# First attention's values with the queries on the partitions, by half rows of the array

## The chip, the cores and the metric

One core of a Trainium2 chip runs the whole program. The metric is the device time in microseconds (us), as the median of several executions. A profiled execution of the kernel before stands beside them; its trace gives every row in this document. Engines are named as the profile does: PE is TensorE (PEld its weight loads), ACT ScalarE, DVE VectorE, POOL GpSimd, SP SyncE.

## The reference

Six blocks in a row act on x of shape (2, 64, 256), all in fp32: a cross attention to a context of (2, 1024, 256), a block with a scan and a small MLP, a mixture of experts, a second cross attention, a gated attention and a second mixture of experts. The change is in the first cross attention. `latent` is the normed x, `inputs` the context, H = 16 heads of D = 64, which share HK = 4 heads of keys and values in groups of G = 4:

```python
q = rmsnorm((latent @ wq.T).reshape(B, S_q, H, D), q_norm_w)
k = rmsnorm((inputs @ wk.T).reshape(B, S_kv, HK, D), k_norm_w)
v = (inputs @ wv.T).reshape(B, S_kv, HK, D)
scores = jnp.einsum('bkgqd,bksd->bkgqs', q, k)
attn = jax.nn.softmax(scores, axis=-1)
out = jnp.einsum('bkgqs,bksd->bkgqd', attn, v)
return out.transpose(0, 2, 1, 3).reshape(B, S_q, H * D) @ wo.T
```

## The kernel before

The program is written out by hand for each engine, with semaphores; each engine runs its list in order. The blocks of the reference follow one another. Work that depends on the context alone, the keys and values of the second attention (`k1_mm`, `v1_mm`), is put between the short steps of the blocks in the middle.

First attention, L614 on TensorE, L888 on ScalarE, L1141 on VectorE. A tile is one pair of heads of one batch element: 128 rows, being 2 heads x 64 queries, against 1024 keys; `TILES` is 16, 8 for each batch element. Four tiles are a group g of `pv`. For tile i:

- `score0` (L460): two matmuls of 64 contracted rows and 512 keys, each in one half of the array's rows, into two PSUM banks of `wide_ps`. Waits for `exp` of tile i - 2, which read the same banks.
- `row_max` (L1022) on VectorE, 128x1024; `exp` (L818) on ScalarE, 128x1024 with the sum of each row into `sums`. The probabilities aren't divided yet.
- `p_turn` (L504): 16 transposes, of 64 queries x 128 keys each, by half rows (`x` is the half), into `tr_ps[0]` and `tr_ps[1]`. Waits for the copies of the tile before.
- `pt_even` (L825, ScalarE) and `pt_odd` (L1044, VectorE): copies of these two banks into `pt`, keys on the partitions. `pt` holds 8 tiles.
- `pv` (L541), for a group of four tiles, in four parts of two key blocks each: the values are the weights (128 keys x 64 features), the probabilities of two tiles are moved (256 columns). Two matmuls fill the upper and lower 64 partitions of one bank, with features on the partitions and queries along the row. Part `part` of group g is issued in iteration 6 + 4g + part of the loop (L563); the last group ends four iterations behind the last turn.
- Since queries lie along the row there, the sums must be spread over the partitions: `inv_sum` (L1027, VectorE) takes the reciprocals of four tiles and repeats each 64 times in `acc`, `inv_spread` (L520) turns that by four matmuls with the identity, `inv_read` (L835, ScalarE) copies it, and `pv_read` (L1054, VectorE) multiplies, which writes `oT`, the output projection's operand.
- The output projection (L617 to L623): 8 matmuls of 128x128 weights and 256 columns into `bank_a`. What follows (the addition to x at L1151, the next norm, the scan) needs all of it.

An iteration of TensorE's loop issues `score(i)`, then `p_turn(i - 2)`, then a part of `pv`. The other engines' loops have the same i: ScalarE `pt_even(i - 2)` then `exp(i)`, VectorE `row_max(i)` then `pt_odd(i - 2)`. The second attention goes through the same functions with l = 1 and has another shape of values (L554 to L559).

SyncE waits at L292 for the last `pv` before it issues the loads of `fc`, `proj`, `w1` and `w2`, which lie on `pt`. GpSimd does the powers of -0.5 for the norms (`rsqrt`, L316) and is idle in the first attention once it has made `wkv_lo` (L353).

Of the kernel before, what the change touches and what calls it, by code (L numbers as in the profile page):

```python
# [26 lines left out]
P = 128  # L27
# [51 lines left out]
def build(nc, t):  # L79

    with ExitStack() as ctx:
# [39 lines left out]

        kT1 = place("kT1", [P, KT, B * S], F32, r_k)
# [66 lines left out]
        banks = [ctx.enter_context(nc.psum_tensor(f"bank{i}", [P, 512], F32)) for i in range(4)]  # L189
# [15 lines left out]


# [61 lines left out]
        def _(sp):  # L268
# [23 lines left out]
            sp.wait_ge(sem("pv0"), 4)  # L292
# [18 lines left out]
        def _(pool):  # L311
# [43 lines left out]

            for name in ROOTS[1:]:
                rsqrt(name)
# [3 lines left out]
        def _(pe):  # L361
# [28 lines left out]
            def k1_mm(n):  # L390

                ft, keys, bank, swap = k1_piece(n)
                if n == 0:
                    pe.wait_ge(sem("wkv_split1"), 2)
                if n >= 2:
                    pe.wait_ge(sem("kT1"), n - 1)
                else:
                    pe.wait_ge(sem("pv_read0"), 4)
# [121 lines left out]
            def inv_spread(l, g):  # L520

                pe.wait_ge(sem(f"inv_sum{l}"), g + 1)
                if g >= 2:
                    pe.wait_ge(sem(f"pv_read{l}"), g - 1)
                elif g == 0 and l == 0:
                    pe.wait_ge(sem("kT0"), NCTX // 2)
                    pe.wait_ge(sem("v0"), NCTX)
                elif g == 0:
                    pe.wait_ge(sem("kT1"), 8)
                for j in range(4):  # L530
                    if l == 0:
                        half = slice(D0 * (j // 2), D0 * (j // 2 + 1))
                        out = inv_bank(g)[half, (j % 2) * P:(j % 2 + 1) * P]
                        inv = acc[:, D0 * j:D0 * (j + 1)]
                    else:
                        out = inv_bank(g)[32 * j:32 * j + 32, 0:P]
                        inv = acc[:, 32 * j:32 * j + 32]
                    mm = pe.matmul(out, inv, ident, start=True, stop=True)
                mm.then_inc(sem(f"inv_spread{l}"), 1)

            def pv(l, g, part):  # L541

                pe.wait_ge(sem(f"pt_even{l}"), 4 * g + 4)
                pe.wait_ge(sem(f"pt_odd{l}"), 4 * g + 4)
                b, hf = divmod(g, 2)
                for kt in range(2 * part, 2 * part + 2):
                    v = vals[:, b * NKEY + kt, :]
                    if l == 0:
# [5 lines left out]
                    else:  # L554
                        for j in range(4):
                            f = P * hf + 32 * j
                            mm = pe.matmul(pv_ps[g % 2][32 * j:32 * j + 32, 0:P], v[:, f:f + 32],  # L557
                                           pt[:, (2 * g + j // 2) % 4, kt, (j % 2) * P:(j % 2 + 1) * P],
                                           start=(kt == 0), stop=(kt == NKEY - 1))  # L559
                if part == 3:  # L560
                    mm.then_inc(sem(f"pv{l}"), 1)

            def attention(l):  # L563
                for i in range(TILES + 6):
                    if i < TILES and (l == 1 or i >= 2):
                        score(l, i)
                    if l == 1 and i == 1:
                        v1_mm(14, 15)
                    if 2 <= i < TILES + 2:
                        p_turn(l, i - 2)  # L570
                    if i >= 6:
                        g, part = divmod(i - 6, 4)
                        if part == 0:
                            inv_spread(l, g)
                        pv(l, g, part)
# [38 lines left out]
            attention(0)  # L614
# [3 lines left out]
            for k in range(8):  # L618
                if k % 4 == 0:
                    pe.wait_ge(sem("pv_read0"), 3 + k // 4)  # L620
                mm = pe.matmul(bank_a[:, 0:D], oT[:, k].rearrange("p b t -> p (b t)"), wo0[:, k, :],
                               start=(k == 0), stop=(k == 7))
# [74 lines left out]
            attention(1)  # L697
# [72 lines left out]
        def _(act):  # L770
# [25 lines left out]
            def v1_copy(*tiles):  # L796

                for i in tiles:
                    act.wait_ge(sem("v1_mm"), i + 1)
                    if i == 0:  # L800
                        act.wait_ge(sem("pv0"), 4)
# [23 lines left out]
            def pt_even(l, i):  # L825
# [4 lines left out]
                if i >= 8 and i % 4 == 0:  # L830
                    act.wait_ge(sem(f"pv{l}"), i // 4 - 1)
# [3 lines left out]
            def inv_read(l, g):  # L835

                act.wait_ge(sem("inv_spread%d" % l if g == 3 else "pv%d" % l), g + 1)
                if g >= 1:
                    act.wait_ge(sem(f"pv_read{l}"), g)
                n = (D, P)[l]  # L840
                act.activation(inv_all[:, 0:n], inv_bank(g)[:, 0:n], ACT.Copy).then_inc(sem("inv_all"), 1)

            def attention(l):
                for i in range(TILES + 4):
                    if i >= 10 and i % 4 == 2:
                        inv_read(l, (i - 10) // 4)
                    if i == TILES + 3:
                        inv_read(l, 3)
                    if 2 <= i < TILES + 2:
                        pt_even(l, i - 2)  # L850
                    if i < TILES:
                        exp(l, i)
                    if l == 1 and i < 2:
# [34 lines left out]
            attention(0)  # L888
# [39 lines left out]
            attention(1)  # L928
# [29 lines left out]
        def _(dve):  # L958
# [68 lines left out]
            def inv_sum(l, g):  # L1027


                dve.wait_ge(sem(f"exp{l}"), 4 * g + 4)  # L1030
                if g >= 1:
                    dve.wait_ge(sem(f"inv_spread{l}"), g)
                link(dve.reciprocal(rsum[:], sums[:, l, 4 * g:4 * g + 4]))
                if l == 0:
                    ins = dve.tensor_copy(acc[:].rearrange("p (j d) -> p j d", j=4),
                                          rsum[:].unsqueeze(2).to_broadcast([P, 4, D0]))
                else:
                    ins = dve.tensor_tensor(acc[:, 0:P].rearrange("p (j d) -> p j d", j=4),
                                            rsum[:].unsqueeze(2).to_broadcast([P, 4, 2 * D1]),
                                            const("pairmask").unsqueeze(1).to_broadcast([P, 4, 2 * D1]),  # L1040
                                            ALU.mult)
                ins.then_inc(sem(f"inv_sum{l}"), 1)

            def pt_odd(l, i):  # L1044
# [4 lines left out]
                if i >= 8 and i % 4 == 0:  # L1049
                    dve.wait_ge(sem(f"pv{l}"), i // 4 - 1)  # L1050
# [3 lines left out]
            def pv_read(l, g):  # L1054
                dve.wait_ge(sem("inv_all"), 4 * l + g + 1)
                dve.wait_ge(sem(f"pv{l}"), g + 1)
                b, hf = divmod(g, 2)
                if l == 0:
                    dve.tensor_tensor(oT[:, 4 * hf:4 * hf + 4, b, :],
                                      pv_ps[g % 2][:, 0:256].rearrange("p (g t) -> p g t", g=4),  # L1060
                                      inv_all[:].rearrange("p (g t) -> p g t", g=4),
                                      ALU.mult).then_inc(sem("pv_read0"), 1)
                else:
                    link(dve.tensor_tensor(scratch[:, 0:P], pv_ps[g % 2][:, 0:P], inv_all[:, 0:P], ALU.mult))
                    then(dve, dve.scalar_tensor_tensor(oT[:, hf, b, :], scratch[:, 0:T], col("bv1", hf),
                                                       scratch[:, T:2 * T], ALU.add, ALU.add),
                         "pv_read1", g + 1)

            def attention(l):
                for i in range(TILES + 7):  # L1070
                    if i < TILES and (l == 1 or i >= 2):
                        row_max(l, i)
                    if l == 1 and i == 1:
                        dve.tensor_tensor(x_bias[:], xs[:], row("bo1"), ALU.add).then_inc(sem("x_bias0"), 1)
                    if 2 <= i < TILES + 2:
                        pt_odd(l, i - 2)
                    if i >= 5 and i % 4 == 1 and i < TILES + 4:
                        inv_sum(l, (i - 5) // 4)
                    if i >= 10 and i % 4 == 2:
                        pv_read(l, (i - 10) // 4)  # L1080
# [60 lines left out]
            attention(0)  # L1141
# [85 lines left out]
            attention(1)  # L1227
# [141 lines left out]
```

## Time and profile before

| | |
|---|---|
| median of 3 executions | 216.13 us (215.3 to 216.4) |
| profiled execution, time | 215.41 us |
| profiled execution, span from first to last instruction | 213.5 us |
| granted TensorE clock, mean | 0.999 |
| PE busy | 191.2 us (90%), 1738 matmul records |
| PEld busy | 141.0 us (66%) |
| DVE busy | 133.0 us (62%) |
| ACT busy | 111.2 us (52%) |
| POOL busy | 31.5 us (15%) |

The busy time of PE is a sum over records whose ends are modelled, so 90% is not a PE at its peak. The chain of work that ended last follows the last instruction back, each time to what released it; it gives 74% of the span to PE, 10% to DVE and 5% to ACT. In it L515 (turns of probabilities, both attentions) has 7%, L475 (first scores) 7% and L550 (first values) 6%. DMA has 2% of it, all at the start. A matmul in fp32 shows as two weight loads and two matmul records, a transpose as one of each.

### The profile page before, as it was taken

What the parts mean: (1) busy time and instruction counts of PE and PEld (TensorE: products, weight loads), DVE (VectorE), ACT (ScalarE), POOL (GpSimd) and SP (SyncE); (2) the same over time, 40 slices, a digit from 0 to 9 for tenths busy, and PEclk for the clock granted to TensorE, in tenths of its full rate; (3) what the DMA queues carried; (4) which work ended last, traced back from release to release, by engine and by line L of the source; (5) the groups of instructions that cost most, each with busy time, mean ns of one, the idle gap of its engine ahead of it and who ended that gap; (6) DMA issues with size and microseconds to landing.
All of it is one profiled execution on the core that took longest, in us unless ns stands there. A gap on an engine that the chain in (4) does not pass through costs nothing.

```text
span 213.5 us, 4419 instructions
## 1 busy us (share of the span) xinstructions
PE 191.2 (90%) x1738; PEld 141.0 (66%) x1738; DVE 133.0 (62%) x290; ACT 111.2 (52%) x227; POOL 31.5 (15%) x39
## 2 busy tenths in 40 slices
PE   0799999979999999999999998999997875889993
PEld 0576888544555556789897894465665753679991
DVE  2563685579676764155346636988996353577774
ACT  2654676789676763044264377888886213022220
POOL 1239995620000000021010100000000010100000
PEclk9999999999999999999999999999999999999999
DMA  6998000000000000490000001993006500000000
GB/s 183 393 416 326 0 0 6 0 0 3 0 3 0 3 0 3 160 426 6 0 0 3 3 0 28 427 425 158 3 3 196 225 0 0 3 2 0 0 3 25
DMA packets 4035, 18.32 MB, mean 86 GB/s; under 512 B 808, under 2 KB 1712, under 8 KB 2992
## 3 DMA queue, kind: packets, MB, share of 16 engines
q1 hardware_dynamic: 4016, 18.05, 21.9%
q8 instruction: 14, 0.23, 0.4%
q14 instruction: 5, 0.04, 0.1%
HBM read 17.91 MB, written 0.13 MB: 85 GB/s over the span
## 4 chain that ended last, share of the span: by engine, by line
PE 74%; DVE 10%; issue 7%; ACT 5%; DMA 2%; POOLq 0%; POOL 0%; SPq 0%; DVEq 0%
PE bank L385 12%; PE bank L515 7%; PE wide L475 7%; PE bank L588 6%; PE bank L550 6%; PE wide L494 6%; PE bank L403 5%; PE bank L420 5%; PE wide L588 4%; DVE nmx L1024 3%; PE bank L765 3%; PE bank L557 3%; ACT prob L822 2%; DMA wkv_raw<-in_wkv 2%; DVE pt L1051 2%
## 5 line engine op out<-in xcount | busy, mean ns | idle before, releaser
L1024 DVE TENSOR_REDUCE nmx<-wide 128x1 f32<-128x1024 f32 x32 | 39.1, 1223 | 13.5 <-PE wide L475 7.9
L822 ACT ACTIVATE prob<-wide,nmx 128x1024 f32<-128x1024 f32 x32 | 35.7, 1114 | 5.4 <-DVE nmx L1024 4.8
L515 PEld LDWEIGHTS bank<-consts,prob 64*128 64x128 f32 x512 | 20.3, 138 | 22.4 <-issue 20.7
L832 ACT ACTIVATE pt<-bank 128x512 f32<-128x512 f32 x32 | 19.1, 598 | 13.1 <-PE bank L515 12.9
L515 PE MATMUL bank<-consts,prob 64*128 64x64 f32 x512 | 22.0, 225 | 3.5 <-DVE pt L1051 2.6
L319 POOL TENSOR_TENSOR sm<-sm,half 128x1 f32<-128x1 f32 x8 | 4.4, 553 | 138.9 <-DVE sm L971 133.5
L1051 DVE COPY pt<-bank 128x512 f32<-128x512 f32 x32 | 21.8, 683 | 3.8 <-PE bank L515 3.7
L475 PE MATMUL wide<-kT,qT 64*128 64x512 f32 x64 | 18.1, 641 | 1.4 <-ACT prob L822 0.8
L588 PEld LDWEIGHTS bank<-zT,wgu 128*128 128x128 f32 x136 | 17.5, 192 | 2.1 <-issue 1.4
L588 PE MATMUL bank<-zT,wgu 128*128 128x128 f32 x136 | 18.0, 276 | 0.8 <-DVE hid L1273 0.8
L494 PE MATMUL wide<-kT,qT 64*128 64x512 f32 x64 | 17.8, 636 | 0.2 <-ACT prob L822 0.2
L385 PE MATMUL bank<-wkv_hi,ctx_hi 128*128 128x512 f32 x32 | 12.0, 458 | 6.7 <-ACT ctx_hi L861 6.7
L327 POOL TENSOR_TENSOR krs<-kss,half 128x4 f32<-128x4 f32 x16 | 16.1, 1009 | 9.3 <-DVE kss L1007 9.3
L550 PE MATMUL bank<-pt,vals 128*64 128x256 f32 x128 | 16.5, 386 | 0.0
L953 ACT ACTIVATE hid<-bank 128x128 f32<-128x128 f32 x17 | 4.7, 278 | 17.7 <-PE bank L588 17.7
L1007 DVE TENSOR_REDUCE kss<-ksq 128x4 f32<-128x260 f32 x16 | 6.7, 421 | 10.8 <-ACT ksq L778 10.6
L793 ACT ACTIVATE kT<-bank,cols 128x512 f32<-128x512 f32 x8 | 5.5, 688 | 12.5 <-PE bank L403 12.5
L802 ACT ACTIVATE vals<-bank 128x256 f32<-128x256 f32 x16 | 6.1, 384 | 11.1 <-PE bank L420 11.1
L385 PEld LDWEIGHTS bank<-wkv_hi,ctx_hi 128*128 128x128 f32 x32 | 5.9, 206 | 7.8 <-ACT ctx_hi L861 6.7
L385 PE MATMUL bank<-wkv_lo,ctx_hi 128*128 128x512 f32 x32 | 10.9, 424 | 0.0
L778 ACT ACTIVATE ksq<-bank 128x256 f32<-128x256 f32 x16 | 6.2, 384 | 9.0 <-PE bank L385 8.9
L765 PE MATMUL bank<-wdn,hid 128*128 128x256 f32 x34 | 10.1, 384 | 0.7 <-DVE acc L1286 0.7
(192 smaller groups left out, 336.2 us busy)
## 6 DMA issues: line engine op xcount, KB each, us to landing
wgu<-in_wgu SPq DMA_DIRECT2D x1, 2304.0 KB, 15.9
wdn<-in_wdn SPq DMA_DIRECT2D x1, 2176.0 KB, 8.7
w<-in_w SPq DMA_DIRECT2D x2, 1024.0 KB, 7.5
wgu<-in_wgu SPq DMA_DIRECT2D x1, 2048.0 KB, 10.8
ctx_raw<-in_ctxT SPq DMA_DIRECT2D x3, 512.0 KB, 8.1
wq<-in_wq SPq DMA_DIRECT2D x1, 1024.0 KB, 7.3
wo<-in_wo SPq DMA_DIRECT2D x1, 1024.0 KB, 12.2
watt<-in_watt SPq DMA_DIRECT2D x1, 1024.0 KB, 4.8
```

The costliest lines, as they stand in the source:

```text
L327: pool.tensor_tensor(krs[:, i % 2], kss[:, i % 2], half[:, 0:4], ALU.pow).then_inc(sem("krs"), 1)
L385: mm = pe.matmul(kv_bank(i)[:], a[:, k, sl], w[:, k, :], start=(n == 0 and k == 0), stop=(n == 2 and k == KT - 1))
L475: mm = pe.matmul(scores(0, i)[:, c * 512:(c + 1) * 512], qT0[at:at + 64, b, 2 * r:2 * r + 2, :], kT0[at:at + 64, pair, b * S + c * 512:b * ...
L494: mm = pe.matmul(scores(1, i)[:, c * 512:(c + 1) * 512], qT1[at:at + 64, b, KT * c + ft, 2 * (j % 2):2 * (j % 2) + 2], kT1[at:at + 64, ft, ...
L515: mm = pe.transpose(tr_ps[x][:, kt * T:(kt + 1) * T], prob[at, i % 3, kt * P:(kt + 1) * P], ident[at, at])
L550: mm = pe.matmul(pv_ps[g % 2][64 * j:64 * j + 64, 0:256], v[:, (2 * hf + j) * D0:(2 * hf + j + 1) * D0], pt[:, (2 * g + j) % 4, kt, :], st ...
L588: mm = pe.matmul(out, lhs(k), rhs(k), start=(k == 0), stop=(k == n - 1))
L765: pe.matmul(banks[2 + m % 2][:, 0:D], hid[:, m % 2, 1, :], wdn[:, m, :], start=True, stop=True).then_inc(sem("exp_dn"), 1)
L822: act.activation(prob[:, i % 3], scores(l, i)[:], ACT.Exp, bias=nmx[:, l, i:i + 1], accum_out=sums[:, l, i:i + 1]).then_inc(sem(f"exp{l}"), 1)
L832: act.activation(pt_half(i, 0), tr_ps[0][:].rearrange("p (k q) -> p k q", k=NKEY), ACT.Copy).then_inc(sem(f"pt_even{l}"), 1)
L1024: dve.tensor_reduce(nmx[:, l, i:i + 1], scores(l, i)[:], AX.X, ALU.max, negate=True).then_inc(sem(f"nmx{l}"), 1)
L1051: dve.tensor_copy(pt_half(i, 1), tr_ps[1][:].rearrange("p (k q) -> p k q", k=NKEY)).then_inc(sem(f"pt_odd{l}"), 1)
```

## The change

The values of the first attention are computed the other way around, tile by tile. In `pv0(i)` the turned probabilities are the weights (64 keys x 128 queries) and the values are moved (64 columns), by half rows: keys 0 to 63 of each block in one half of the array's rows into bank 0, keys 64 to 127 in the other into bank 1. Queries are then on the partitions, so that the reciprocals of the sums are factors of a partition: no spreading by matmuls. The two banks have to be added, and the result has to be turned for the output projection.

- TensorE: `pv0(i - 3)` stands in iteration i from i = 3 on. In iterations 7, 11 and 15 it is left out and made up one later (`pv0(i - 4)`, then `pv0(i - 3)`), since the bank is read there. `inv_spread` and `pv` stay for the second attention alone (`pv1`).
- ScalarE: `o_read(g)` copies both banks (128 x 2 x 256) into `o_parts`, in place of `inv_read`, four times.
- GpSimd: `o_scale(g)` for the first three groups, a sum of the two parts and a product with the reciprocals. VectorE does that for the last group, and the reciprocals (`inverse`).
- At the end of the loop: `o_turn(g)` turns the output by half rows (four transposes a group) into `bank_c` and `bank_d`; ScalarE and VectorE copy them into `oT` (`oT_keep`). Twelve transposes stand ahead of `pv0(15)`; half of the output projection comes behind it, then the last group's four transposes, their copies and the other half.
- Semaphore `pv0` now counts tiles, so that SyncE's loads and `v1_copy(0)` wait for tile 15; `k1_mm` waits for the last `o_read`. The rows of `wo0` are ordered anew on the host. `o_sb`, `o_parts` and `inv0` lie in the free half of the keys' region; banks 0 and 1 are one PSUM tensor.

```diff
+            def o_scale(g):
+                o = o_sb[:, 4 * g:4 * g + 4]
+                pool.wait_ge(sem("o_read"), g + 1)
+                then(pool, pool.tensor_tensor(o.rearrange("p i d -> p (i d)"), o_parts[:, 0], o_parts[:, 1],
+                                              ALU.add), "o_sum", g + 1)
+                pool.wait_ge(sem("inv0"), g + 1)
+                pool.tensor_tensor(o, o, inv0[:, 4 * g:4 * g + 4].unsqueeze(2).to_broadcast([P, 4, D0]),
+                                   ALU.mult).then_inc(sem("o_sb"), 1)
...
-                    if l == 0:
-                        for j in range(2):
-                            mm = pe.matmul(pv_ps[g % 2][64 * j:64 * j + 64, 0:256],
-                                           v[:, (2 * hf + j) * D0:(2 * hf + j + 1) * D0],
-                                           pt[:, (2 * g + j) % 4, kt, :],
-                                           start=(kt == 0), stop=(kt == NKEY - 1))
...
+            def pv0(i):
+                pe.wait_ge(sem("pt_even0"), i + 1)
+                pe.wait_ge(sem("pt_odd0"), i + 1)
...
+                elif i % 4 == 0:
+                    pe.wait_ge(sem("o_read"), i // 4)
+                b, r = divmod(i, TILES // B)
+                for kt in range(NKEY):
+                    for x in range(2):
+                        at = slice(64 * x, 64 * x + 64)
+                        mm = pe.matmul(banks[x][:, (i % 4) * D0:(i % 4 + 1) * D0],
+                                       pt[at, (i // 2) % 4, kt, (i % 2) * P:(i % 2 + 1) * P],
+                                       vals[at, b * NKEY + kt, (r // 2) * D0:(r // 2 + 1) * D0],
+                                       start=(kt == 0), stop=(kt == NKEY - 1))
+                mm.then_inc(sem("pv0"), 1)
+            def o_turn(g):
+                for j in range(2):
+                    for x in range(2):
+                        at = slice(64 * x, 64 * x + 64)
+                        mm = pe.transpose((bank_c, bank_d)[x][:, (2 * g + j) * T:(2 * g + j + 1) * T],
+                                          o_sb[at, 4 * g + 2 * j:4 * g + 2 * j + 2].rearrange("p i d -> p (i d)"),
+                                          ident[at, at])
+                return mm
...
+            def attention0():
+                for i in range(2, TILES + 2):
+                    if i < TILES:
+                        score(0, i)
+                    p_turn(0, i - 2)
+                    if i % 4 == 3 and i >= 7 and i < TILES:
+                        continue
+                    if i % 4 == 0 and i >= 8:
+                        pv0(i - 4)
+                    if i >= 3:
+                        pv0(i - 3)
...
-            attention(0)
+            attention0()
+            pe.wait_ge(sem("exp0"), TILES - 1)
+            pe.wait_ge(sem("o_sb"), 3)
+            for g in range(3):
+                mm = o_turn(g)
+            mm.then_inc(sem("o_turn"), 1)
+            pv0(TILES - 1)
...
+            pe.wait_ge(sem("oT_act"), 2)
+            pe.wait_ge(sem("oT_dve"), 2)
+            out0(0, 1, 2, 3)
+            pe.wait_ge(sem("o_last"), 1)
+            o_turn(3).then_inc(sem("o_turn"), 1)
+            pe.wait_ge(sem("oT_act"), 3)
+            pe.wait_ge(sem("oT_dve"), 3)
+            mm = out0(4, 5, 6, 7)
...
+            def o_read(g):
+                act.wait_ge(sem("pv0"), 4 * g + 4)
+                if g >= 1:
+                    act.wait_ge(sem("o_sum"), g)
+                act.activation(o_parts[:], low_ps[:].rearrange("p (x c) -> p x c", x=2)[:, :, 0:4 * D0],
+                               ACT.Copy).then_inc(sem("o_read"), 1)
```

## Rows read from the trace of the kernel before

**Rows 1.** The cores: span and mean granted TensorE clock.

```profile
core 0: 213.5 us, clock 0.999
```

**Rows 2.** The chain, first attention, one settled tile: start, length in us, what.

```profile
60.09 1.06 PE wide L475 x4
61.15 0.49 PE bank L515 x16
61.64 1.01 PE bank L550 x8
62.66 1.06 PE wide L475 x4
```

**Rows 3.** Groups by line and form: xcount, then busy us, mean ns, idle before, releaser.

```profile
L822 ACT ACTIVATE prob<-wide,nmx 128x1024 f32<-128x1024 f32 x32 | 35.7, 1114 | 5.4 <-DVE nmx L1024 4.8
L515 PEld LDWEIGHTS bank<-consts,prob 64*128 64x128 f32 x512 | 20.3, 138 | 22.4 <-issue 20.7 <-ACT prob L822 1.4
L832 ACT ACTIVATE pt<-bank 128x512 f32<-128x512 f32 x32 | 19.1, 598 | 13.1 <-PE bank L515 12.9
...
L550 PEld LDWEIGHTS bank<-pt,vals 128*64 128x64 f32 x128 | 8.4, 136 | 3.2
...
L557 PEld LDWEIGHTS bank<-pt,vals 128*32 128x32 f32 x256 | 6.5, 109 | 0.6
...
L475 PEld LDWEIGHTS wide<-kT,qT 64*128 64x128 f32 x64 | 4.8, 184 | 6.4 <-issue 3.6 <-ACT prob L822 1.9 <-ACT qT L809 0.7
...
L1059 DVE TENSOR_TENSOR oT<-bank,x 128x256 f32<-128x256 f32 x4 | 1.7, 420 | 3.9 <-PE bank L550 3.6 <-ACT x L841 0.3
```

**Rows 4.** The chain: turn of tile 1, the stage's tail, and one expert's matmuls (L588).

```profile
47.18 0.72 PE bank L515 x16
...
81.18 0.69 PE bank L515 x14
...
81.93 0.57 issue
...
83.05 0.66 PE wide L538 x8
83.72 3.45 PE bank L550 x32
87.17 3.65 PE wide L621 x16
...
193.05 0.89 PE bank L588 x8
```

**Rows 5.** Timeline, values to scores: start, us, engine, line, operation, count within narrow windows.

```profile
57.14 0.39 PE L550 MATMUL bank<-pt,vals 128*64 128x256 f32 x2
57.46 0.30 PEld L475 LDWEIGHTS wide<-kT,qT 64*128 64x128 f32 x4 [0.39 <-issue]
...
57.56 0.19 PEld L475 LDWEIGHTS wide<-kT,qT 64*128 64x128 f32 x2
...
57.99 0.60 PE L475 MATMUL wide<-kT,qT 64*128 64x512 f32 x2
```

**Rows 6.** Timeline, weight loads of one turn and of the router (8 columns moved).

```profile
81.11 0.58 PEld L515 LDWEIGHTS bank<-consts,prob 64*128 64x128 f32 x16 [0.38 <-issue]
...
109.14 0.52 PEld L588 LDWEIGHTS wide<-rw,zT 128*128 128x128 f32 x4
...
109.58 0.19 PEld L588 LDWEIGHTS wide<-zT,w 128*128 128x128 f32 x1
```

**Rows 7.** Timeline of VectorE behind the score of 57.46.

```profile
58.63 1.23 DVE L1024 TENSOR_REDUCE nmx<-wide 128x1 f32<-128x1024 f32 x1 [0.74 <-PE wide L475]
...
59.78 0.68 DVE L1051 COPY pt<-bank 128x512 f32<-128x512 f32 x1
```

**Rows 8.** Timeline, GpSimd's largest operation and VectorE's row maximum beside it.

```profile
40.95 2.89 POOL L353 TENSOR_TENSOR wkv_lo<-wkv_raw,wkv_hi 128x1280 fp32r<-128x1280 f32 x1
...
41.52 1.22 DVE L1024 TENSOR_REDUCE nmx<-wide 128x1 f32<-128x1024 f32 x1
```

More of the change, by code:

```diff
@@ L530, in inv_spread @@
                 for j in range(4):
-                    if l == 0:
[L532 to L544, printed above, removed]
+                    mm = pe.matmul(inv_bank(g)[32 * j:32 * j + 32, 0:P], acc[:, 32 * j:32 * j + 32], ident,
+                                   start=True, stop=True)
+                mm.then_inc(sem("inv_spread1"), 1)
+            def pv0(i):
+                pe.wait_ge(sem("pt_even0"), i + 1)
+                pe.wait_ge(sem("pt_odd0"), i + 1)
+                if i == 0:
+                    pe.wait_ge(sem("kT0"), NCTX // 2)
+                    pe.wait_ge(sem("v0"), NCTX)
+                elif i % 4 == 0:
[9 more added lines that the diff above has]
+                mm.then_inc(sem("pv0"), 1)
@@ new lines, in o_turn, with pv1 @@
+            def o_turn(g):
[6 more added lines that the diff above has]
+                return mm
+            def pv1(g, part):
+                pe.wait_ge(sem("pt_even1"), 4 * g + 4)
+                pe.wait_ge(sem("pt_odd1"), 4 * g + 4)
@@ L547, in pv, with attention1 @@
                     v = vals[:, b * NKEY + kt, :]
-                    if l == 0:
-                        for j in range(2):
-                            mm = pe.matmul(pv_ps[g % 2][64 * j:64 * j + 64, 0:256],
-                                           v[:, (2 * hf + j) * D0:(2 * hf + j + 1) * D0],
-                                           pt[:, (2 * g + j) % 4, kt, :],
-                                           start=(kt == 0), stop=(kt == NKEY - 1))
[L554 to L559, printed above, removed]
-                if part == 3:
-                    mm.then_inc(sem(f"pv{l}"), 1)
-            def attention(l):
+                    for j in range(4):
+                        f = P * hf + 32 * j
+                        mm = pe.matmul(pv_ps[g % 2][32 * j:32 * j + 32, 0:P], v[:, f:f + 32],
+                                       pt[:, (2 * g + j // 2) % 4, kt, (j % 2) * P:(j % 2 + 1) * P],
+                                       start=(kt == 0), stop=(kt == NKEY - 1))
+                if part == 3:
+                    mm.then_inc(sem("pv1"), 1)
+            def attention0():
[9 more added lines that the diff above has]
+                        pv0(i - 3)
+            def attention1():
                 for i in range(TILES + 6):
-                    if i < TILES and (l == 1 or i >= 2):
-                        score(l, i)
-                    if l == 1 and i == 1:
+                    if i < TILES:
+                        score(1, i)
+                    if i == 1:
                         v1_mm(14, 15)
                     if 2 <= i < TILES + 2:
-                        p_turn(l, i - 2)
+                        p_turn(1, i - 2)
                     if i >= 6:
@@ L612, in _, with out0 @@
             score(0, 1)
-            attention(0)
-            loaded(pe, "wo0")
[L618 to L622, printed above, removed]
+            attention0()
+            pe.wait_ge(sem("exp0"), TILES - 1)
+            pe.wait_ge(sem("o_sb"), 3)
+            for g in range(3):
+                mm = o_turn(g)
+            mm.then_inc(sem("o_turn"), 1)
+            pv0(TILES - 1)
+            loaded(pe, "wo0")
+            def out0(*blocks):
+                for k in blocks:
+                    mm = pe.matmul(bank_a[:, 0:D], oT[:, k].rearrange("p b t -> p (b t)"), wo0[:, k, :],
+                                   start=(k == 0), stop=(k == 7))
+                return mm
+            pe.wait_ge(sem("oT_act"), 2)
[6 more added lines that the diff above has]
+            mm = out0(4, 5, 6, 7)
             mm.then_inc(sem("out0_mm"), 1)
@@ L695, in _ @@
             v1_mm(13)
-            attention(1)
+            attention1()
             def wvo_mm(k):
@@ new lines, in inv_read, with attention0 @@
+            def inv_read(g):
+                act.wait_ge(sem("inv_spread1" if g == 3 else "pv1"), g + 1)
+                if g >= 1:
+                    act.wait_ge(sem("pv_read1"), g)
+                act.activation(inv_all[:, 0:P], inv_bank(g)[:, 0:P], ACT.Copy).then_inc(sem("inv_all"), 1)
+            def attention0():
+                for i in range(TILES + 2):
+                    if i >= 7 and i % 4 == 3:
+                        o_read((i - 7) // 4)
+                    if i >= 2:
+                        pt_even(0, i - 2)
+                    if i < TILES:
+                        exp(0, i)
+                act.wait_ge(sem("o_turn"), 1)
+                oT_keep(0, 4, 0)
+                oT_keep(0, 2, 1)
+                o_read(3)
+                act.wait_ge(sem("o_turn"), 2)
+                oT_keep(2, 2, 1)
@@ L853, in attention @@
-                    if l == 1 and i < 2:
+                        exp(1, i)
+                    if i < 2:
                         v1_copy(14 + i)
@@ L886, in _ @@
                 k_keep(p)
-            attention(0)
+            attention0()
             v1_copy(0, 1)
@@ L926, in _ @@
             k1_keep(7)
-            attention(1)
+            attention1()
             act.wait_ge(sem("wvo_mm"), 2)
@@ L1069, in attention, with inverse, oT_keep @@
-            def attention(l):
+            def inverse(g):
+                dve.wait_ge(sem("exp0"), 4 * g + 4)
+                dve.reciprocal(inv0[:, 4 * g:4 * g + 4], sums[:, 0, 4 * g:4 * g + 4]).then_inc(sem("inv0"), 1)
+            def oT_keep(r0, n, b):
+                dve.tensor_copy(oT_heads[:, r0:r0 + n, 1, b, :],
+                                bank_d[:, (4 * b + r0) * T:(4 * b + r0 + n) * T].rearrange("p (r t) -> p r t", r=n)
+                                ).then_inc(sem("oT_dve"), 1)
@@ new lines, in attention0 @@
+            def attention0():
+                for i in range(2, TILES + 2):
+                    if i < TILES:
+                        row_max(0, i)
+                    pt_odd(0, i - 2)
+                    if i >= 5 and i % 4 == 1:
+                        inverse((i - 5) // 4)
+                dve.wait_ge(sem("o_turn"), 1)
+                oT_keep(0, 4, 0)
+                oT_keep(0, 2, 1)
+                o = o_sb[:, TILES - 4:TILES]
+                dve.wait_ge(sem("o_read"), 4)
+                link(dve.tensor_tensor(o.rearrange("p i d -> p (i d)"), o_parts[:, 0], o_parts[:, 1], ALU.add))
+                dve.wait_ge(sem("inv0"), 4)
+                dve.tensor_tensor(o, o, inv0[:, TILES - 4:TILES].unsqueeze(2).to_broadcast([P, 4, D0]),
+                                  ALU.mult).then_inc(sem("o_last"), 1)
+                dve.wait_ge(sem("o_turn"), 2)
+                oT_keep(2, 2, 1)
@@ L1139, in _ @@
                     row_max(0, (i - NCTX - 2) // 2)
-            attention(0)
+            attention0()
             dve.wait_ge(sem("decay"), 2)
@@ L1225, in _ @@
                                   const("headmask")[:, x:x + 1], None, ALU.mult).then_inc(sem("qT1_dve"), 1)
-            attention(1)
+            attention1()
             dve.wait_ge(sem("x_bias0"), 1)
```

115 lines of the change are left out of this document (56 added, 59 removed).

## Prediction, made blind

> **What bounds the kernel now.** I read the clock first: one core, 213.5 us of span, granted clock 0.999, so every matmul row here was taken at 2.4 GHz [rows 1]. Then the chain of work that ended last, in order of time, for the stage that the change rewrites (first attention, about 44 to 91 us). The reader should see that in the settled part every piece of the chain belongs to TensorE and that three pieces repeat for each of the 16 tiles: scores 1.06, turning the probabilities 0.49, values 1.01, so one tile every 2.57 us [rows 2]. ScalarE needs per tile 1.11 for the exponential and 0.60 for a copy, VectorE 1.23 and 0.68: both under 2 us, with slack [rows 3, 7]. So TensorE sets the pace, and what the change does to TensorE's slots decides the time. After the last turn stands a tail that is again TensorE's: 0.57 of waiting and two short VectorE pieces, the spread of the inverse sums, 3.45 for the last group's values, 3.65 for the output projection [rows 4].
>
> **How TensorE's time is made up.** An fp32 matmul leaves two weight loads and two matmul records. The values of one group are 32 records in 3.45 us, two column halves side by side, so 16 slots of 0.216 for 256 moving columns [rows 4]; 64 moving columns would take 0.054. The other cost is the load. By form, the record of a load takes 109 ns for 32 columns, 136 for 64 columns and 184 for the 64x128 load of the scores [rows 3]: (136-109)/32 = 0.84 and (184-136)/64 = 0.75 ns a column, which is some 100 ns of loading for 128 columns. Two rows give it directly. The second pair of loads of a score tile starts 0.10 after the first, although both row halves start together [rows 5]; and the router's four matmuls move only 8 columns, yet its four loads fill 109.14 to 109.58, where the next matmul's begins, 0.110 each [rows 6]. The turns are the exception: the record of their load of the same 64x128 shape takes 138, and 16 of them start within 0.58, so (0.58-0.14)/7 = 0.063 for a pair [rows 3, 6].
>
> **Values, the step that decides.** Before, a tile's share is 4 matmuls with 128x64 weights and 256 moving columns: 4 paired slots x 0.216 = 0.86, and about 0.15 more at the changes of shape, 1.01 [rows 2]. After, the queries are the weights: 8 key blocks x 2 row halves = 16 matmuls, each with a 64x128 load and only 64 moving columns, twice each: 16 paired slots. The moving columns need 16 x 0.054 = 0.86, the same work; but each slot needs a fresh 128-column load. That a load runs beside the matmul ahead of it in the same rows is seen in the expert stage, where 8 records with 128x128 weights and 128 moving columns (0.107 of moving and 0.11 of loading each) take 0.89, or 0.111 each and not 0.22 [rows 4]. So a slot is the larger of 0.054 and the load. I take 0.113: 0.110 of the router, and a little for starting two halves, as the turns' 0.063 stands to the 0.053 of 64 columns. 16 x 0.113 = 1.81 us a tile, where 1.01 stood. No trace row has this slot itself; its bounds are 0.062 (as the turns' pairs) and 0.226 (the halves' loads one after another).
>
> **What it gives back.** Scores, turns and values now have one shape of array (64 rows x 128 columns). In the trace the last pair of values starts at 57.14 and moves 0.216, to 57.36, and the load of the next score starts at 57.46 [rows 5]: 0.10 lost. With equal moving columns and two changes of shape less, a tile would be some 0.2 shorter if loads cost nothing; that is the first rival, below. The Trainium skill, "TensorEngine Tiling (Array Packing)", section Key Properties, has the rule behind it, that changing the tiling mode drains TensorE; the 0.10 agrees. A score's pair starts at 57.46, loads 0.10 and hands over at 57.99 [rows 5], so moves 0.43; scores are 2 x 0.43 = 0.86, plus one 0.11 load behind values. Turns: 8 x 0.063 = 0.50, the last of them under the next load, 0.45.
>
> **The sum over the loop.** The turn of tile 1 starts at 47.18 and ends by 47.7 [rows 4]; until there nothing changes (the first values come behind it). From there to the end of the last turn the new order has 14 values x 1.81 = 25.3, 12 scores x 0.86 = 10.3, 10 loads of scores behind values x 0.11 = 1.1, 14 turns x 0.45 = 6.3. In the iterations 7, 11 and 15 no values are issued. The next turn then needs VectorE's copy of the turn before, which is behind a row maximum: score load at 57.46, maximum at 58.63, copy 59.78 + 0.68 = 60.46, that is 3.0 after the score, and 0.1 until TensorE goes on [rows 7]; TensorE has for that time two scores and one turn, 2.3: a stall of 0.8, twice, and 1.7 the third time, where no score follows. 3.3 together. Sum 46.3, end of the last turn 94.0. Before, the last turn's records stand at 81.18 + 0.69 = 81.87 [rows 4], of which the last record's modelled end is near 0.2: 81.7. The loop loses 12.3 us.
>
> **The tail.** Before: 81.7 to 87.17 + 3.65 = 90.82, less 0.2 of modelled end, 8.95. After: values of tile 14, 1.9; turning three groups of outputs, 12 transposes in 6 pairs, 0.4; values of tile 15, 1.9, with the copies of what was turned beside them; half of the projection, 1.8. Beside that half run ScalarE's read of the last group (128x512, 0.60 [rows 3]), VectorE's sum and product (128x256, 0.42 each [rows 3]) and three handovers of 0.1 to 0.2: 1.8, just hidden. Then 4 transposes and a copy, in the open, 0.25 + 0.6, and the other half, 1.8. Sum 8.65: a gain of 0.3. The spreads of inverse sums (0.66 at the end [rows 4], four of them) and VectorE's products are gone; that is inside these sums.
>
> **Edits at nothing.** GpSimd gets six operations of 128x256; its nearest row is 2.89 for one of 128x1280 [rows 8], so under 2.89 each, and the last two are needed 8 us after they can start; what is queued behind them, the roots of the norms, comes after the projection. If that cover were gone, the open part is two of them, under 6 us. That GpSimd slows VectorE beside it, the trace speaks against: a row maximum under GpSimd's 2.89 us subtraction took 1.22 [rows 8]. ScalarE waits for values of tile 3 ahead of its copy and exponential of iteration 7, but they end before the turn that the copy needs anyway; cost if not, 0.6 each. SyncE's loads of fc, proj, w1 and w2 now wait for tile 15's values, some 4.6 us ahead of the projection's end where it was 3.6, so they don't come late. Reciprocals: 4 short ones on an engine with slack. What follows the projection hangs on it alone, so the loss stays whole.
>
> **Sum.** 12.3 - 0.3 = 12.0 us. The profiled execution took 215.4 (span 213.5), 0.7 less than the median 216.1: 227.4 on its own scale, 228.1 on the median's. Each 10 ns of the slot is worth 16 x 16 x 0.010 = 2.6 us; so the change breaks even at a slot of 0.066.
>
> **Rivals.** (1) *Faster:* loads go as those of the turns do, slot 0.062, and the drains are gone: 256 x -0.051 = -13.1, so -1.1, 215.0 us. For it: the same 64x128 shape, neighbours in the stream, and the 0.10 of a change of shape [rows 5]. Against: the load record of an fp32 matmul of that shape takes 184, not 138 [rows 3], and the score's own loads 0.10 apart [rows 5]. It decides only below 0.066. 4%. (2) *Load after move:* in one row half a load doesn't run beside the matmul, slot 0.054 + 0.110 = 0.164: +13.1, 241 us. The expert stage speaks against it (0.111 [rows 4]), but with one full array, not two halves; 5%. The Trainium skill has this as a rule, "TensorE: Matmul & The Clock Gate", section The mechanism (a load overlaps matmuls in flight only in other row groups); the expert rows disagree with it. (3) *Halves one after the other:* slot 0.226, +28.9, 257 us; the scores' and turns' pairs start together [rows 5, 6], against it; 5%. (4) *Half hidden:* slot 0.07 to 0.10, 217 to 224 us; no row for it; 6%. (5) That values placed early fill idle time of the loop's start is in the sum already; if the stalls of 3.3 don't come, 225.
>
> **How the numbers follow.** Forecast 228 (slot 0.110 to 0.130, stalls as worked out) has 78%. The range: down, slot 0.110 (-0.8) and no stalls (-3.3) give 224; up, slot 0.125 (+3.1) and two more stalls of 0.8 give 233. Outside lie rivals 2 and 3 above it and 1 and 4 below it, 20% together. A measurement of this kernel tells 0.5% (1.1 us) from no change. Faster 4% (rival 1), same 2% (slot near 0.066), slower 94%.
>
> **What would show it.** Loads at the new values line: 32 a tile, records near 184 ns, pairs 0.11 apart, 1.8 us a tile; a tile period of 3.2; TensorE idle for VectorE's copy in iterations 8, 12 and 16; no gap of 0.1 at the turn of shapes; the projection's end near 103 instead of 90.8, and everything behind it shifted by as much. Records near 138 ns at 0.062 would make the prediction wrong on the fast side, gaps of 0.16 or more on the slow side.

## The result, and the profile after

| | before | changed |
|---|---|---|
| median | 215.95 us | 229.02 us |
| ratio, 95% interval | | 1.058 (1.055 to 1.061) |
| span of the profiled execution | 213.5 us | 226.0 us |
| mean granted TensorE clock in it | 0.999 | 0.992 |

The change makes the kernel 5.8% slower. Executions over 1.5% above the fastest of the same kernel are in the medians but in no ratio: here one of the changed kernel's four (238.46 us, mean clock 0.946), below two of the seven with idle matmuls (235.45 and 235.95 us) and three of the twelve with earlier reciprocals (217.00 to 217.34 us, 0.980 to 0.981). All readings of the changed kernel are of its profiled execution of 227.78 us.

First come the groups of the changed kernel by line and form, where L567 is the new values line, L497 the scores, L537 the turns, L578 the turns of the output (columns as in [rows 3]).

```profile
L567 PE MATMUL bank<-vals,pt 64*128 64x64 f32 x512 | 31.1, 272 | 0.0
L567 PEld LDWEIGHTS bank<-vals,pt 64*128 64x128 f32 x512 | 30.1, 188 | 0.0
...
L537 PEld LDWEIGHTS bank<-consts,prob 64*128 64x128 f32 x512 | 20.9, 139 | 22.9 <-issue 19.7 <-ACT prob L886 2.9
...
L497 PEld LDWEIGHTS wide<-kT,qT 64*128 64x128 f32 x64 | 5.2, 187 | 2.8 <-ACT prob L886 1.9 <-ACT qT L873 0.7 <-issue 0.2
...
L369 POOL TENSOR_TENSOR o_sb<-o_parts 128x256 f32<-128x256 f32 x3 | 2.2, 727 | 40.6 <-ACT o_parts L906 40.6
```

512 loads for 16 tiles are the 32 a tile that were worked out, and their record is 188 ns, that of the scores' load (187) and not that of the turns' (139). The line fills PEld for 30 us, as much as PE: loads and matmuls stand side by side.

Then the chain of the changed kernel, in order of time: the turn of tile 1, one settled tile, the tail.

```profile
46.71 0.72 PE bank L537 x16
47.42 1.79 PE bank L567 x32
49.21 0.91 PE wide L497 x4
50.12 0.49 PE bank L537 x16
50.61 1.79 PE bank L567 x32
52.40 0.91 PE wide L497 x4
...
93.23 0.50 PE bank L537 x16
93.73 1.79 PE bank L567 x32
95.51 0.38 PE wide L578 x12
95.89 1.79 PE bank L567 x32
97.68 1.92 PE wide L675 x8
99.60 0.29 PE wide L578 x4
99.89 0.02 issue
99.91 0.30 DVE oT L1151
100.21 0.14 issue
100.35 1.97 PE wide L675 x8
102.31 1.43 PE bank L442 x12
```

Against [rows 2], values have gone from 1.01 to 1.79 a tile, scores from 1.06 to 0.91, turns stay at 0.49: a tile takes 52.40 - 49.21 = 3.19, where it took 2.57. 1.79 / 16 is a slot of 0.112. The tail [rows 4] has lost its 3.45 and its waits.

The timeline around one change from values to scores, in the changed kernel (columns as in [rows 5]), answers to the 0.10 that was lost there before.

```profile
58.03 0.76 PE L567 MATMUL bank<-vals,pt 64*128 64x64 f32 x10
...
58.53 0.34 PEld L497 LDWEIGHTS wide<-kT,qT 64*128 64x128 f32 x4
58.59 0.68 PE L497 MATMUL wide<-kT,qT 64*128 64x512 f32 x2
```

The score's loads begin at 58.53, while the records of the values last until 58.79: they don't wait for the array to run empty. And the waits of TensorE ahead of the turns behind the iterations without values, by the timeline:

```profile
61.72 0.71 PE L537 MATMUL bank<-consts,prob 64*128 64x64 f32 x16 [0.61 <-DVE pt L1141]
...
75.33 0.71 PE L537 MATMUL bank<-consts,prob 64*128 64x64 f32 x16 [0.62 <-DVE pt L1141]
...
88.94 0.28 PE L537 MATMUL bank<-consts,prob 64*128 64x64 f32 x2 [1.53 <-DVE pt L1141]
```

**Where the time went.** From the turn of tile 1 to that of tile 15 it took 81.11 - 47.18 = 33.93 before [rows 4, 6]. It takes 93.03 - 46.71 = 46.32 now (the records of the last turn start at 93.03 in the timeline), 12.4 more. From there to the end of the projection it was 90.82 - 81.11 = 9.71 and is 102.31 - 93.03 = 9.28, 0.4 less. The stage began 0.47 earlier in this execution. So the projection ends 11.5 later; the span is 12.5 longer. The missing 1.0 comes behind it. Of it 0.7 lies in the gated attention: GpSimd's root ahead of it starts 11.50 later than before (183.88 against 172.38), the router's matmuls behind it 12.22 later (197.47 against 185.25). The other 0.3 is the copy of the output to memory at the very end, 2.0 us in place of 1.7. Two stretches of the changed kernel in the gated attention show what happened there (us, busy time of each engine with its instructions, then the granted clock, DMA share and GB/s):

```profile
188.00:191.80 3.80, 1.60 (x10) 1.06 (x8) 1.77 (x6) 1.49 (x6) 0.00 (x0) 1.00 0.00 0
191.80:195.20 3.40, 3.02 (x8) 2.24 (x9) 1.61 (x6) 0.00 (x0) 0.00 (x0) 0.50 0.00 0
```

From 191.8 to 195.2 the clock stands at 0.50, 1.2 GHz; ahead of it TensorE was busy for 1.60 of 3.80 us. The same work in the profile of before ran at 1.00.

### The profile page after: what moved, and what is told of

It reads as the page before. It is cut to its first block, busy times and chain, and to the rows that moved or that the text cites. A ratio compares the mean times of both kernels' runs of the same rounds, so it can differ in the third digit from the quotient of the medians.

```text
span 226.0 us, 5170 instructions
## 1 busy us (share of the span) xinstructions
PE 201.9 (89%) x2106; PEld 160.5 (71%) x2106; DVE 131.9 (58%) x287; ACT 113.0 (50%) x230; POOL 35.4 (16%) x45
## 4 chain that ended last, share of the span: by engine, by line
PE 78%; DVE 10%; ACT 5%; issue 3%; DMA 2%; SPq 0%; POOL 0%; DVEq 0%
PE bank L567 13%; PE bank L407 11%; PE bank L537 7%; PE bank L636 6%; PE wide L516 6%; PE wide L636 5%; PE wide L497 5%; PE bank L425 5%; PE bank L442 4%; PE bank L829 3%; PE bank L592 3%; DVE nmx L1118 3%; ACT prob L886 2%; DVE pt L1141 2%; DMA ctx_raw<-in_ctxT 2%
## 5 line engine op out<-in xcount | busy, mean ns | idle before, releaser
L537 PEld LDWEIGHTS bank<-consts,prob 64*128 64x128 f32 x512 | 20.9, 139 | 22.9 <-issue 19.7
L567 PE MATMUL bank<-vals,pt 64*128 64x64 f32 x512 | 31.1, 272 | 0.0
L567 PEld LDWEIGHTS bank<-vals,pt 64*128 64x128 f32 x512 | 30.1, 188 | 0.0
L537 PE MATMUL bank<-consts,prob 64*128 64x64 f32 x512 | 22.2, 224 | 5.4 <-DVE pt L1141 4.6
L497 PE MATMUL wide<-kT,qT 64*128 64x512 f32 x64 | 17.8, 623 | 1.4 <-ACT prob L886 0.8
L1101 DVE TENSOR_REDUCE kss<-ksq 128x4 f32<-128x260 f32 x16 | 6.8, 422 | 10.2 <-ACT ksq L842 10.1
L857 ACT ACTIVATE kT<-bank,cols 128x512 f32<-128x512 f32 x8 | 5.5, 688 | 12.5 <-PE bank L425 12.5
L407 PE MATMUL bank<-wkv_hi,ctx_lo 128*128 128x512 f32 x32 | 10.5, 411 | 0.0
```

Source lines behind the costliest of these rows:

```text
L407: mm = pe.matmul(kv_bank(i)[:], a[:, k, sl], w[:, k, :], start=(n == 0 and k == 0), stop=(n == 2 and k == KT - 1))
L497: mm = pe.matmul(scores(0, i)[:, c * 512:(c + 1) * 512], qT0[at:at + 64, b, 2 * r:2 * r + 2, :], kT0[at:at + 64, pair, b * S + c * 512:b * ...
L537: mm = pe.transpose(tr_ps[x][:, kt * T:(kt + 1) * T], prob[at, i % 3, kt * P:(kt + 1) * P], ident[at, at])
L567: mm = pe.matmul(banks[x][:, (i % 4) * D0:(i % 4 + 1) * D0], pt[at, (i // 2) % 4, kt, (i % 2) * P:(i % 2 + 1) * P], vals[at, b * NKEY + kt ...
```

## The experiments

All edits but those of the last group are to the changed kernel.

### Half the weight columns

```diff
-                        mm = pe.matmul(banks[x][:, (i % 4) * D0:(i % 4 + 1) * D0],
-                                       pt[at, (i // 2) % 4, kt, (i % 2) * P:(i % 2 + 1) * P],
+                        mm = pe.matmul(banks[x][0:T, (i % 4) * D0:(i % 4 + 1) * D0],
+                                       pt[at, (i // 2) % 4, kt, (i % 2) * P:(i % 2) * P + T],
```

> The changed kernel with half the weight columns in each matmul of the first values (64 queries of one head, not 128 of two), the moved 64 columns and the number of instructions as before. It leaves out the second head of each tile, so half of the first attention's output is missing. Theory (the slot is the load): a pair takes 0.054 to 0.062 us in place of 0.112, a tile's values about 1.0 in place of 1.79 with two changes of array shape come back at 0.1 each, so -0.7 x 16 = -11, about 217 us where the changed kernel's profiled execution took 227.8. Rival (the slot is set by the number of instructions, 64 a tile): no change, 228 us.

218.67 us, ratio 1.013 (1.011 to 1.015), 1.7 over the theory's 217; the profiled execution took 216.45 at a clock of 1.000, the other eight stand at 0.980 to 0.992. Its chain has:

```profile
48.23 1.06 PE wide L497 x4
...
49.79 1.08 PE bank L567 x32
...
59.91 2.01 PE bank L567 x64
```

Same number of instructions, same moved columns, half the columns to load: 1.08 a tile in place of 1.79. Where two tiles' values follow each other, the second adds 2.01 - 1.08 = 0.93, a slot of 0.058. Instructions are not what a slot costs. The scores are back at 1.06: with the array cut another way for the values, the change of shape costs again what the change had saved.

### Twice the moved columns

```diff
-                        mm = pe.matmul(banks[x][:, (i % 4) * D0:(i % 4 + 1) * D0],
+                        mm = pe.matmul(banks[x][:, (i % 4) * P:(i % 4 + 1) * P].rearrange("p (c d) -> p c d", c=2),
...
-                                       vals[at, b * NKEY + kt, (r // 2) * D0:(r // 2 + 1) * D0],
+                                       vals[at, b * NKEY + kt, (r // 2) * D0:(r // 2 + 1) * D0
+                                            ].unsqueeze(1).to_broadcast([64, 2, D0]),
```

> The changed kernel with the moved columns doubled: each matmul of the first values moves its 64 columns twice, into 128 of the bank, of which the first 64 are read. Same loads. Theory (load and move run side by side, the load of 0.112 is the longer): 0.107 of moving fits under it, time within 1 us of 228. Rival 2 (load after move): 256 slots x 0.054 = +13.7, 241 us.

229.01 us, ratio 1.060 (1.057 to 1.064), against 1.058 without. In its chain:

```profile
51.77 1.84 PE bank L567 x32
53.61 0.86 PE wide L497 x4
...
54.96 1.84 PE bank L567 x32
```

The values line reads 1.84, the scores behind it 0.86, and a tile 54.96 - 51.77 = 3.19, as before the edit. Twice the moving is free, because it lies under the load; that also ends rival 2, in which load and move add up. The two experiments together name the price of a slot: the load of 128 columns.

### The row halves one after the other

```diff
-                for kt in range(NKEY):
-                    for x in range(2):
+                for x in range(2):
+                    for kt in range(NKEY):
```

> The changed kernel with the two row halves issued one after the other (8 key blocks of half 0, then 8 of half 1) and not in turns; same matmuls, results the same. Theory (a load has to wait until its own half's earlier matmul has started, and only the other half's runs beside it): 32 slots of 0.112 in place of 16, +1.79 x 16 = +28.6, about 256 us. Rival (the order doesn't matter, the engine pairs them anyway): 228 us.

265.76 us, ratio 1.231 (1.221 to 1.241), 10 us over what the theory gave, and not for the theory's reason alone. A window within one half shows five loads, and the chain where the scores of two neighbouring tiles start:

```profile
47.90 0.64 PEld L567 LDWEIGHTS bank<-vals,pt 64*128 64x128 f32 x5
```

```profile
60.71 0.91 PE wide L497 x4
...
65.13 1.06 PE wide L497 x3
```

(0.64 - 0.188) / 4 = 0.113 for a load, now one at a time: a half's loads queue behind each other and only the other half's run beside them. But a tile takes 65.13 - 60.71 = 4.42 and not 3.19 + 1.79 = 4.98: in the chain, pieces of the scores and of the turns stand between those of the values, so the first half's matmuls of the next work start beside the second half's of this. 16 x 1.23 = 19.7 us. The two profiled spans are 265.7 - 226.0 = 39.7 apart, so 20 us are left (17 by the medians), and the clock accounts for them: a mean of 0.910 over 265.7 us is 23.9 us lost, 0.992 over 226.0 is 1.8. Two stretches of the same profile:

```profile
60.00:75.00 15.00, 14.39 (x153) 13.13 (x152) 5.37 (x6) 5.90 (x10) 1.34 (x2) 0.88 0.00 1
75.00:90.00 15.00, 15.00 (x104) 13.57 (x103) 3.73 (x5) 3.10 (x5) 0.00 (x0) 0.55 0.01 1
```

PE shows busy for all of 15.00 us and the granted clock is 0.55, so mostly 1.2 GHz. It had been at 0.88 in the stretch ahead, with PE busy 14.39 of 15: 2.4 GHz until 71.5 us and 1.2 from there. In the values each slot loads for 0.113 and moves for 0.054.

### Values in every iteration

```diff
-                    if i % 4 == 3 and i >= 7 and i < TILES:
-                        continue
-                    if i % 4 == 0 and i >= 8:
-                        pv0(i - 4)
```

> The changed kernel with values issued in every iteration from 3 on, also in 7, 11 and 15, behind the wait for the read of the bank that stands there already. Theory: the read of the bank ends while TensorE is at the scores and the turn of the same iteration, so it blocks nothing, and the three stalls for VectorE's copy (0.8, 0.8, 1.7) go: -3.3 us, about 225. Rival: the matmuls wait for ScalarE's read and all that is behind them comes later, so no gain or a loss, 228 or more.

224.83 us, ratio 1.039 (1.034 to 1.044). The profiled span is 222.9, 3.1 less than 226.0, at the same clock of 0.992. In its chain iteration 7, with the wait for the bank's read, looks like all others:

```profile
60.78 1.79 PE bank L567 x32
62.57 0.91 PE wide L497 x4
63.48 0.49 PE bank L537 x16
63.97 1.79 PE bank L567 x32
```

In the stage alone it is 3.4: from the turn of tile 1 to the last turn 90.40 - 47.29 = 43.11, against 93.23 - 46.71 = 46.52; the medians are 4.2 apart. So 3.1 to 3.4 of the 12.5 us are not the loads' but the schedule's: the gaps left for reading the bank weren't needed, and each made TensorE wait for VectorE.

### The clock in the gated attention

```diff
+            keep_warm(4, oT_flat)
             pe.wait_ge(sem("att_exp"), 1)
```

> The changed kernel with four idle matmuls (256 columns into a bank that nobody reads) put into the gated attention, where TensorE waits for its exponential. Theory: the 1 us that the changed kernel loses behind the output projection is a stretch of 3.4 us at half the granted clock, 191.8 to 195.2 us, behind a stretch in which TensorE was nearly idle; with TensorE busy there the clock stays whole: -1.0 us, 227, mean granted clock 0.999 in place of 0.992. Rival: the stretch of low clock stays or moves, 228, or the added matmuls hold up the attention's own by up to 1 us.

227.07 us, ratio 1.052 (1.049 to 1.054): 0.6% less than 1.058. Five of the seven executions have a mean clock of 1.000, as the theory wants; the profiled one (235.45 us, 0.963) lost time elsewhere, which the last section shows. With values in every iteration as well:

> Values in every iteration and the four idle matmuls together. Theory: -3.3 and -1.0 add up, about 223.5 us, still slower than the kernel before, since 16 tiles x 0.6 us of loads stay. Rival: with the stage 3.3 us shorter the stretch of low clock isn't there, and the sum is -3.3 or -4.3 whatever the idle matmuls do, 224.

223.28 us, ratio 1.035 (1.032 to 1.038), profiled span 221.5 at a clock of 1.000. Against 222.9 of the profile with values in every iteration alone, 1.4 less. The two gains add up within the noise. What is left, 3.5%, is 16 x (3.19 - 2.57) = 9.9 us of longer tiles, less what the stage gives back elsewhere.

### One load for each matmul

```diff
+        pt_r = place("pt_r", [P, 4, NKEY, 256], F32R, r_pt)
...
-                                       pt[at, (i // 2) % 4, kt, (i % 2) * P:(i % 2 + 1) * P],
-                                       vals[at, b * NKEY + kt, (r // 2) * D0:(r // 2 + 1) * D0],
+                                       pt_r[at, (i // 2) % 4, kt, (i % 2) * P:(i % 2 + 1) * P],
+                                       vals_r[at, b * NKEY + kt, (r // 2) * D0:(r // 2 + 1) * D0],
```

> The changed kernel with the turned probabilities and the values of the first attention kept as fp32r, so that a matmul of them has one weight load and one moving pass in place of two each; shape, order and moved columns as before. It gives up precision in that product. Theory (a slot is a load of 0.112 whatever the data): 8 slots in place of 16, 0.9 us a tile in place of 1.79, -0.89 x 16 = -14, about 214 us. Rival (moving 64 fp32r columns is slow, or their load is): a slot longer than 0.112, at 0.2 no change from 228.

220.16 us, ratio 1.019 (1.015 to 1.022), 6 us above the theory's time. The slot is as the theory has it, 0.87 / 8 = 0.109 (chain):

```profile
50.89 0.87 PE bank L570 x16
...
80.10 2.29 PE bank L570 x32
82.40 0.93 PE bank L540 x16
83.32 1.65 PE bank L570 x16
84.98 0.71 PE wide L581 x12
85.69 1.65 PE bank L570 x16
87.34 3.71 PE wide L678 x8
```

The miss is in the tail, where the same line takes 1.65 and a half of the projection 3.71. That stretch is at half clock:

```profile
81.20:91.40 10.20, 10.20 (x84) 8.82 (x82) 2.24 (x6) 1.75 (x4) 0.00 (x0) 0.50 0.29 105
```

10.2 us at 0.50 cost 5.1, nearly all of the 6; without them the profiled execution, of 219.10 us, would stand at 214.0, the theory's time.

### A faster kernel

The tail of before [rows 4] waits for the inverse sums. In the kernel before, VectorE's reciprocals and their repetition go ahead of its last copy:

```diff
+                    if i == TILES + 1:
+                        inv_sum(l, 3)
                     if 2 <= i < TILES + 2:
                         pt_odd(l, i - 2)
-                    if i >= 5 and i % 4 == 1 and i < TILES + 4:
+                    if i >= 5 and i % 4 == 1 and i < TILES:
                         inv_sum(l, (i - 5) // 4)
```

> The kernel before, with the last reciprocals and their repetition on VectorE put ahead of its last copy of turned probabilities, in both attentions. Theory: TensorE's spread of the last inverse sums then finds its operand ready, and of the wait of 0.57 us ahead of the last group's values about 0.4 goes in each attention: -0.8 us, 215.2, ratio 0.996. Rival: TensorE then waits for the last copy itself, which comes 0.45 later: no change.

214.99 us, ratio 0.995 (0.991 to 0.998). The mean over all twelve executions is 215.39 us against 215.97, 0.3% less, and that isn't clear of no change; the stronger sign is in the trace. The chain of its first attention's tail has no wait left:

```profile
81.34 0.64 PE bank L515 x16
81.98 1.01 PE bank L550 x8
82.99 0.49 PE wide L538 x8
83.48 3.45 PE bank L550 x32
```

From the last turn to the last group's values it is 83.48 - 81.34 = 2.14, where [rows 4] have 83.72 - 81.18 = 2.54: the 0.4 expected. In the second attention, from the turn at 164.64 to the first matmul behind the values at 168.18, it is 3.54, where the kernel before has 168.96 - 164.88 = 4.08. With the idle matmuls too:

> The kernel before with the earlier last reciprocals and four idle matmuls in the gated attention, where TensorE waits for its exponential. Theory: the executions of the kernel with the earlier reciprocals at a mean granted clock of 1.0 took 213.8 to 214.7, those at 0.98 to 0.99 took 215.3 to 217.3; with the clock kept whole all take near 214.3, ratio 0.993. Rival: the low clock comes elsewhere, 215, ratio 0.995 or more.

214.37 us, ratio 0.993 (0.990 to 0.997) over all six executions, the lowest of all. The intervals of the two overlap, so that the second part adds anything isn't shown. The idle matmuls alone, in the kernel before:

> The kernel before with the four idle matmuls alone. Theory: a low clock in that place costs the kernel before nothing that its median shows, so no change, within 0.3 us of 215.9; what the same matmuls gain in the changed kernel is then its own. Rival: the gain is as large as there, 1 us or more.

215.18 us, ratio 0.997 (0.994 to 1.000). The gain is 0.7 us, its interval just clear of nothing, and lies between theory and rival. So of the 1.4 us that they bring the changed kernel, part is not its own, and how much isn't settled.

## Why the prediction was right, and where it was off

It said 228 us (224 to 233); the median is 229.02.

- **The slot.** It was predicted as 0.113 from the router's loads [rows 6] and the scores' [rows 5]; it measured 0.112, 1.79 a tile for 1.81. Halving the load and doubling the move showed that it is the load, and only the load. The trace of before had no such slot, but it had its price three times: as the length of a record, as a distance of two loads, and as a matmul too short to hide one.
- **Rival 1** (loads as the turns') falls by the record of 188 ns; a change of shape does cost about 0.1, as [rows 5] and the scores' 0.91 and 1.06 show, but that was 0.15 against 0.78 of loading. **Rival 2** (load after move) falls by the doubled move. The rule of the Trainium skill, "TensorE: Matmul & The Clock Gate", section The mechanism, that a load overlaps only matmuls of other row groups, doesn't hold here: with the moved columns doubled each half's loads ran beside its own matmuls, 0.107 of moving and 0.112 of loading in a slot of 0.112, and the measurement decides. **Rival 3** (halves one after the other) was priced at 257 us. It doesn't happen in the order of the change; made to happen, it cost 266, with 4.42 a tile where its price assumed 4.98, and a fall of the clock that it had not in it.
- **The stalls.** 3.3 were predicted from [rows 7]. TensorE's waits are 0.61, 0.62 and 1.53, and the turn behind each takes 0.71 in place of 0.49, 3.4 together; taking away their cause gave 3.4 in the stage and 3.1 in the span. "If the stalls of 3.3 don't come, 225": 224.83.
- **The loop and the tail.** The loop was predicted to lose 12.3 and lost 12.4, the tail to gain 0.3 and gained 0.4; the tile's period of 3.2 is 3.19.
- **Edits at nothing.** GpSimd's sums took 0.73 each, and no piece of the chain in this stage is GpSimd's.
- **The step that failed:** "What follows the projection hangs on it alone, so the loss stays whole". It grew by 1.0 us from the stage to the span, 0.7 of it by a stretch at half clock in the gated attention that the profile of before doesn't have, 0.3 by the copy of the output. The idle matmuls in front of that stretch took 1.4 us away, but they gained 0.7 in the kernel before as well. And that profile of before is not typical of its kernel: of the 41 executions of the kernel before that stand beside the experiments, 23 have a mean clock of 0.988 to 0.992, as the changed kernel's profile has, and they are no slower (mean 216.0 us, the other 18 215.9). So that the change itself brings the low clock is not shown; where it lies in those executions isn't known, and why it costs them nothing stays open.

## What to carry to other kernels

Count the columns that a matmul loads as well as those that it moves: in fp32, 128 loaded columns cost 0.112 us twice a matmul, and the moved ones are free up to 128. Swapping the operands kept the moved columns here (128 records of 256 became 512 of 64) and made the loaded ones eight times as many (128 loads of 64 columns became 512 of 128), so look for the narrowest matmul in the trace for the price. And before a gap is left in a loop for a bank's read, look whether the engine would wait at all.

## What was not expected of the hardware

TensorE's clock fell under load. With the halves one after the other it was granted 0.55 from 75 to 90 us with PE busy 15.00 of 15.00 us, and with one load for each matmul 0.50 for 10.2 us at 10.20 us of busy time. In the profile of before, all of the first attention ran at 2.4 GHz. The price is plain: the same 16 records take 0.87 at 2.4 GHz and 1.65 there.

It happens to the changed kernel too. In the profiled execution of the run with idle matmuls (235.45 us) the clock stands at 0.50 from 90.8 to 107.9 us, through the last values and half of the projection:

```profile
92.00:100.00 8.00, 8.00 (x87) 8.00 (x86) 0.78 (x2) 0.60 (x1) 0.00 (x0) 0.50 0.01 2
```

The cause isn't shown. That TensorE loads for longer than it moves is common to the start of these stretches, but it isn't enough: the same work in the changed kernel's own profile ran at a clock of 1.00.

```profile
89.65 3.57 PE bank L567 x64
```

A rival that no run tests alone is the wait ahead. The stretches from 90.8 here and from 81.2 with one load begin 1.2 and 1.8 us after TensorE resumed from the last wait for VectorE's copy; of the four with the halves one after the other, two begin 3.3 and 2.2 us after such a wait (at 71.5 and 115.9 us), but two begin 8 and 24 us after one (at 54.5 and 92.0), and the changed kernel's own profile has the last wait, of 1.53 us, without a fall behind it. With values in every iteration, which takes these waits out, none of nine executions has a mean clock under 0.992; of the eleven of the changed kernel that keep them, without and with idle matmuls, three have 0.946 to 0.964. That is too few to settle it.
